# Own regions of sorted rows for each expert, places counted pair by pair, and scatters that begin in attention

**Profile.** One profiled execution on the slowest core, in us unless ns is written; L12 is line 12 of the kernel. 1 busy time (PEld: TensorE's weight loads), 2 busy tenths in 40 slices (PEclk: granted clock), 3 DMA queues, 4 the chain that ended last, 5 costly groups with the idle time before them and its releaser, 6 DMA issues.

```text
span 565.5 us, 10738 instructions
## 1 busy us (share of the span) xinstructions
PE 479.8 (85%) x3472; PEld 361.6 (64%) x3473; DVE 320.1 (57%) x760; ACT 221.8 (39%) x371; POOL 234.0 (41%) x400
## 2 busy tenths in 40 slices
PE   3757999999999899978999904999999999999800
PEld 3434555556465555555665603999999999999800
DVE  6377868778776663677455411454444454444437
ACT  3213665666666567533434301333333333333100
POOL 8404305455472323105777771244333334444310
PEclk9965999999999999998999966999999999999965
DMA  3835321374657102084111135667777777776267
GB/s 99 245 135 185 114 86 37 112 152 118 182 112 179 47 23 93 20 305 137 57 52 47 61 112 194 232 247 279 275 270 277 266 270 259 276 269 255 91 216 243
DMA packets 54917, 93.75 MB, mean 166 GB/s; under 512 B 6827, under 2 KB 31314, under 8 KB 54738
## 3 DMA queue, kind: packets, MB, share of 16 engines
q1 hardware_dynamic: 42758, 69.35, 34.6%
q0 software_dynamic: 6016, 14.31, 9.8%
q10 hardware_dynamic: 6112, 9.71, 5.2%
HBM read 21.98 MB, written 16.40 MB: 68 GB/s over the span
## 4 chain that ended last, share of the span: by engine, by line
PE 60%; POOL 13%; DVE 11%; issue 6%; DMA 4%; ACT 2%; ACTq 1%; SPq 0%; POOLq 0%; DVEq 0%
PE ps_b L1726 12%; POOL rows_sorted L624 11%; PE ps_mx L1698 10%; PE ps_s L1698 10%; PE ps_o L1482 8%; PE ps_mx L1432 4%; DVE mx L714 4%; PE ps_s L1463 2%; DMA KS<-split_k_lo 2%; PE ps_o L1690 2%; PE ps_b L1506 1%; PE ps_a L1407 1%; PE ps_a L1531 1%; PE ps_b L1495 1%; DVE y_in L1143 1%
## 5 line engine op out<-in xcount | busy, mean ns | idle before, releaser
L645 POOL DMA_INDIRECT results<-x_all x76 | 72.7, 957 | 126.1 <-DVE x_all L1107 114.5
L1340 ACT ACTIVATE act_g<-ps_mx 128x512 f32<-128x512 f32 x76 | 45.5, 598 | 113.3 <-PE ps_mx L1698 112.5
L1101 DVE TENSOR_TENSOR hid<-act_g,ps_s 128x512 f32<-128x512 f32 x76 | 52.3, 688 | 63.8 <-PE ps_s L1698 63.8
L714 DVE TENSOR_REDUCE mx<-ps_mx 128x4 f32<-128x1024 f32 x60 | 73.1, 1218 | 23.2 <-PE ps_mx L1432 23.2
L1192 ACT ACTIVATE probs<-ps_s 128x1024 f32<-128x1024 f32 x64 | 65.5, 1024 | 45.8 <-PE ps_s L1463 45.3
L624 POOL DMA_INDIRECT rows_sorted<-x_all,pos x64 | 62.6, 978 | 34.5 <-issue 18.6
L1726 PE MATMUL ps_b<-w_down,hid 128*128 x608 | 74.2, 275 | 0.9 <-DVE x_all L1107 0.9
L1698 PE MATMUL ps_mx<-rowsT,h2T 128*128 128x256 f32 x456 | 71.0, 291 | 2.3 <-DVE rowsT L1094 2.1
L1726 PEld LDWEIGHTS ps_b<-w_down,hid 128*128 128x128 f32 x608 | 70.9, 192 | 1.1 <-issue 1.1
L1482 PE MATMUL ps_o<-probs,V 128*32 128x256 f32 x512 | 69.8, 393 | 0.0
L1698 PE MATMUL ps_s<-rowsT,h2T 128*128 128x256 f32 x456 | 67.6, 284 | 0.0
(11 more groups left out here) (249 smaller groups left out, 699.8 us busy)
## 6 DMA issues: line engine op xcount, KB each, us to landing
h2T<-w_gate SPq DMA_DIRECT2D x38, 512.0 KB, 3.0
h2T<-w_up SPq DMA_DIRECT2D x38, 512.0 KB, 3.9
x_all<-rows_sorted SPq DMA_DIRECT2D x38, 130.0 KB, 2.3
rows_sorted<-pad_row POOLq DMA_DIRECT2D x4, 1216.0 KB, 11.2
QS<-split_q_hi SPq DMA_DIRECT2D x14, 256.0 KB
KS<-split_k_hi SPq DMA_DIRECT2D x14, 256.0 KB
x<-in_L_attn_x_dram SPq DMA_DIRECT2D x1, 2048.0 KB, 8.3
h2T<-h2c SPq DMA_DIRECT2D x8, 256.0 KB, 3.2
```

The costliest lines, as they stand in the source:

```text
L645: pool.indirect_dma_start(results, bass.IndirectOffsetOnAxis(ap=rows_in[k][:, m, ID_COL:ID_COL + 1].bitcast(U32), axis=0), y_rows[k][:, m, ...
L714: dve.tensor_reduce(mx[h][:, c // 2, :].rearrange("p (e g) -> p e g", e=2)[:, :, 2 * (c % 2):2 * (c % 2) + 2], bank, AX.X, ALU.max)\
L1101: dve.tensor_tensor(hid[par][:, 2 * h:2 * h + 2, :].rearrange("p c t -> p (c t)"), act_g[h][:, :], up_ps[h], ALU.mult)\
L1340: act.activation(act_g[h][:, :], gate_ps[h], ACT.Silu).then_inc(s["silu_done"], 1)
```

**Starting point.**

| what | before |
|---|---|
| median of 3 runs | 564.78 us (564.04 to 566.48) |
| profiled execution | 567.24 us, span 565.5 us |
| TensorE (PE) busy | 479.8 us, 85% |
| VectorE (DVE) busy | 320.1 us, 57% |
| ScalarE (ACT) busy | 221.8 us, 39% |
| GpSimd (POOL) busy | 234.0 us, 41% |
| chain that ended last: PE, POOL, DVE | 60%, 13%, 11% |
| sorted-row scatters, POOL, 64 | 62.6 us busy, 978 ns each |

**Task.**

```python
h = layernorm(x) * (1 + ca) + sa
x = x + ga * attention(h)                 # 16 sequences, 8 heads of 16
h = layernorm(x) * (1 + cb) + sb          # 4096 tokens
logits = h @ router_w.T                   # 7 experts
top_vals, top_idx = top_k(logits, 2)
top_w = softmax(top_vals)
combine = sum(one_hot(top_idx, 7) * top_w[..., None], axis=1)
routed = swiglu(h, w_gate, w_up, w_down)  # per expert 128 -> 512 -> 128
mixed = einsum("end,ne->nd", routed, combine)
x = x + gb * (mixed + swiglu(h, sw_gate, sw_up, sw_down))
```

**Modification.**

`rows_sorted` is no longer packed: each expert has a region of 4096 + 256 rows, so that a token's place needs only the counts of the pairs before it. Ranks, choices, weights and places of pair p - 3 are worked out in the slots of pair p, on VectorE, ScalarE and TensorE, and the places are finished in slot 0 of the next pair. GpSimd scatters pair p - 4 in pair p, ahead of and behind `normalise`. The tail does pair 4's scatter and then pairs 5 to 7. Padding rows are written behind each expert's last row by 7 DMAs once counts are known, in place of the filling of all rows in pairs 2 to 5. The experts' groups read their rows at a row number from a table.

```diff
 
+REGION = TOKENS + GROUP
+PAD_TILES = EXPERTS * GROUP_TILES
+SPARE_GROUPS = GROUPS - TOP * TOKENS // GROUP
+SPARE_TILES = SPARE_GROUPS * GROUP_TILES
+SORTED = EXPERTS * REGION + SPARE_GROUPS * GROUP
+DUMPS = (PAD_TILES + SPARE_TILES) * P
...
@@ -436,8 +455,14 @@
             keep_h2(Pair(3, 1))
 
             def load_rows(j, k):
-                sp.dma_start(rows_in[k], rows_sorted[bass.ds(j * GROUP, GROUP), :].rearrange("(m p) d -> p m d", p=P))\
+                row = sp.value_load(group_row[0:1, bass.ds(j, 1)], min_val=0, max_val=SORTED - GROUP)
+                sp.dma_start(rows_in[k], rows_sorted[bass.ds(row, GROUP), :].rearrange("(m p) d -> p m d", p=P))\
                   .then_inc(rows_loaded[k], DMA)
+
+            def pad_expert(e):
+                row = sp.value_load(pad_at[0:1, e:e + 1], min_val=0, max_val=EXPERTS * REGION - GROUP)
+                sp.dma_start(rows_sorted[bass.ds(row, GROUP), :].rearrange("(m p) d -> p m d", p=P),
+                             pad_tiles[:, GROUP_TILES * e:GROUP_TILES * e + GROUP_TILES, :]).then_inc(s["padded"], DMA)
 
             def expert(j):
                 return sp.value_load(group_expert[0:1, bass.ds(j, 1)], min_val=0, max_val=EXPERTS - 1)
...
             sp.wait_ge(s["table_done"], 1)
+            sp.wait_ge(s["pads_set"], 3)
+            for e in range(EXPERTS):
+                pad_expert(e)
             sp.wait_ge(s["w_low"], 2 * EXPERTS)
             sp.wait_ge(s["su_done"], PAIRS * CHUNKS)
             load_weights(0)
 
-            for h in range(2):
-                for k in range(TOP):
-                    sp.wait_ge(s[f"scattered{k}{h}"], DMA * TOK_TILES // 2)
+            for k in range(TOP):
+                sp.wait_ge(s[f"scattered{k}"], DMA * TOK_TILES)
+            sp.wait_ge(s["padded"], DMA * EXPERTS)
+            sp.wait_ge(s["pads_stored"], 2 * DMA)
             for k in range(2):
...
                 pool.wait_ge(s["tie_done"], p.no + 1)
                 pool.tensor_tensor(wins, wins, ties[:, :, :, :], ALU.add).then_inc(s["cmp_done"], 1)
 
-            def fill_rows(n):
-
-                tiles = GROUPS * GROUP_TILES // 4
-                place = rows_sorted[bass.ds(n * (tiles * P), tiles * P), :].rearrange("(n p) d -> p n d", p=P)
-                pool.dma_start(place[:, :, D:ROW], pad_columns[:, bass.ds(n * tiles, tiles), :]).then_inc(s["pads_stored"], DMA)
-                pool.dma_start(place[:, :, 0:D], pad_row[:, :].rearrange("p (u d) -> p u d", u=1).broadcast_to([P, tiles, D]))\
+            def fill_spare():
+
+                spare = rows_sorted[EXPERTS * REGION:SORTED, :].rearrange("(n p) d -> p n d", p=P)
+                pool.dma_start(spare[:, :, D:ROW], pad_columns[:, :, :]).then_inc(s["pads_stored"], DMA)
+                pool.dma_start(spare[:, :, 0:D], pad_row[:, :].rearrange("p (u d) -> p u d", u=1).broadcast_to([P, SPARE_TILES, D]))\
                     .then_inc(s["pads_stored"], DMA)
 
+            def scatter(k, i0, i1):
+
+                for n in range(TILES * i0, TILES * i1):
+                    pool.indirect_dma_start(rows_sorted, bass.IndirectOffsetOnAxis(ap=pos[:, k, n:n + 1], axis=0),
+                                            row_tile(n), None).then_inc(s[f"scattered{k}"], DMA)
+
+            cols = [0]
+
+            def second_columns(i0, i1):
+
+                pool.wait_ge(s["scattered0"], DMA * TILES * i1)
+                for h in range(2):
+                    pool.tensor_copy(column(i0, i1, h, ID_COL).bitcast(I32), of_tiles(ids[:, 1, :], i0, i1, h)).then_inc(s["cols_set"], 1)
+                    pool.tensor_copy(column(i0, i1, h, W_COL), of_tiles(top_w[1][:, :], i0, i1, h)).then_inc(s["cols_set"], 1)
+                cols[0] += 4
+                pool.wait_ge(s["cols_set"], cols[0])
+
+            def first_rows(i0, i1, n):
+
+                pool.wait_ge(s["consts2"], 14)
+                pool.wait_ge(s["h2t_copied"], i1)
+                pool.wait_ge(s["weights_set"], n)
+                pool.wait_ge(s["pos_done"], n)
+                scatter(0, i0, i1)
+
             def body(p):
+                q = p.no - 4
+                if q >= 0:
+                    first_rows(q, q + 1, q + 1)
                 if exists(p, 3):
                     normalise(p.at(3).no)
-                if 2 <= p.no < PAIRS - 2:
-                    pool.wait_ge(s["pads_set"], 2)
-                    fill_rows(p.no - 2)
+                if q >= 0:
+                    second_columns(q, q + 1)
+                    scatter(1, q, q + 1)
+                if p.no == 2:
+                    pool.wait_ge(s["pads_set"], 3)
+                    fill_spare()
                 if exists(p, -1):
                     normalise2(p.at(-1))
                 if exists(p, -2):
@@ -618,24 +686,12 @@
             compare(Pair(3, 0))
 
 
-            def scatter(k, h):
-                for n in range(TOK_TILES):
-                    if n % TILES // 2 == h:
-                        pool.indirect_dma_start(rows_sorted, bass.IndirectOffsetOnAxis(ap=pos[k][:, n:n + 1], axis=0),
-                                                row_tile(n), None).then_inc(s[f"scattered{k}{h}"], DMA)
-
-            pool.wait_ge(s["pads_stored"], 8 * DMA)
-            for h in range(2):
-                pool.wait_ge(s["cols_set"], 2 * h + 2)
-                scatter(0, h)
-
-            pool.wait_ge(s["table_done"], 1)
-            for h in range(2):
-
-                pool.wait_ge(s[f"scattered0{h}"], DMA * TOK_TILES // 2)
-                set_columns(pool, 1, h)
-                pool.wait_ge(s["cols_set"], 2 * h + 6)
-                scatter(1, h)
+            first_rows(EARLY - 1, EARLY, EARLY)
+            second_columns(EARLY - 1, EARLY)
+            scatter(1, EARLY - 1, EARLY)
+            first_rows(EARLY, PAIRS, EARLY + 1)
+            second_columns(EARLY, PAIRS)
+            scatter(1, EARLY, PAIRS)
 
...
+
+            def wait_steps():
+                dve.wait_ge(s["route_chain"], n_chain[0])
+
+            def rank_tiles(n0, n1):
+
+                step(dve.tensor_reduce(rank[:, n0:n1, :], beats[:, n0:n1, :, :], AX.X, ALU.add))
+
+            def pick(n0, n1, kept):
+
+                t = n1 - n0
+                wait_steps()
+                step(dve.tensor_scalar(kept[:, :, 1:1 + t], rank[:, n0:n1, :].rearrange("p t e -> p e t"), float(TOP) - 0.5, None, ALU.is_lt))
+                step(dve.tensor_tensor(picked[:, :, 0:t, :], rank[:, n0:n1, :].rearrange("p (u t) e -> p u t e", u=1).broadcast_to([P, TOP, t, EXPERTS]),
+                                  to_k[:, :].rearrange("p (k u v) -> p k u v", u=1, v=1).broadcast_to([P, TOP, t, EXPERTS]), ALU.is_equal))
+
+            def sum_picks(n, kept, to, mask):
+
+                wait_steps()
+                if n:
+                    dve.wait_ge(s["places_done"], n)
+                flat = [v[:, :, :].rearrange("p e t -> p (e t)") for v in (to, mask, kept)]
+                dve.tensor_tensor_scan(flat[0], flat[1], flat[2], 0.0, ALU.mult, ALU.add).then_inc(s["picks_summed"], 1)
+
+            def keep_sums(n):
+
+                dve.wait_ge(s["picks_summed"], n + 1)
+                dst = picks if n + 1 < EARLY else late_picks
+                step(dve.tensor_copy(dst[:, :, 0], picks_to[:, :, TILES]))
+
+            def top_gap(n, n0, n1):
+
+                t = n1 - n0
+                wait_steps()
+                lg = logits[:, n0:n1, :].rearrange("p (u t) e -> p u t e", u=1).broadcast_to([P, TOP, t, EXPERTS])
+                step(dve.tensor_tensor(prod[:, :, 0:t, :], picked[:, :, 0:t, :], lg, ALU.mult))
+                wait_steps()
+                step(dve.tensor_reduce(top_l[:, :, 0:t], prod[:, :, 0:t, :], AX.X, ALU.add))
+                wait_steps()
+                if n:
+                    dve.wait_ge(s["gap_exped"], n)
+                dve.tensor_tensor(gap[:, 0:t], top_l[:, 1, 0:t], top_l[:, 0, 0:t], ALU.subtract).then_inc(s["gap_done"], 1)
+
+            def weights(n, n0, n1):
+
+                t = n1 - n0
+                dve.wait_ge(s["gap_exped"], n + 1)
+                step(dve.tensor_scalar(gap_sum[:, 0:t], gap_exp[:, 0:t], 1.0, None, ALU.add))
+                wait_steps()
+                step(dve.reciprocal(top_w[0][:, n0:n1], gap_sum[:, 0:t]))
+                wait_steps()
+                dve.tensor_tensor(top_w[1][:, n0:n1], gap_exp[:, 0:t], top_w[0][:, n0:n1], ALU.mult)
+                for h in range(2):
+                    last = dve.tensor_copy(column(n0 // TILES, n1 // TILES, h, W_COL), of_tiles(top_w[0][:, :], n0 // TILES, n1 // TILES, h))
+                last.then_inc(s["weights_set"], 1)
+
+            def take_places(n, t):
+
+                dve.wait_ge(s["places_done"], n + 1)
+                base = region_lo[:, :].rearrange("p (u e) -> p u e", u=1).broadcast_to([P, t, EXPERTS])
+                dve.tensor_tensor(place[:, 0:t, :], ps_a[:, 0:EXPERTS * t].rearrange("p (e t) -> p t e", e=EXPERTS), base, ALU.add)\
+                   .then_inc(s["place_done"], 1)
+
```

(197 more changed lines are left out.)

20 lines of the change are left out of this document (4 added, 16 removed).

**Estimate beforehand.** TensorE was taken to bound attention and the shared expert, and the sorted-row scatters to hold up the routed experts. 564.8 + 20 + 2.5 - 17.5 - 3 = 566.8, plus 1 for clock dips: 568 us, 8 times in 10 between 560 and 574.

**Effect.** Run time went up by 2.4%.

The changed kernel is slower: 579.08 us (576.83 to 581.31) against 564.41 us (562.75 to 566.48) for the kernel before beside it, four runs each, a ratio of 1.024 (95% interval 1.019 to 1.029). Timed again later, it took 577.66 us against 565.25 us, a ratio of 1.021 (1.017 to 1.025).

What follows compares the result with a forecast made beforehand.

Steps and rivals of the forecast that it cites:

- The cause and its direction: Attention, slot 0 of pairs 3 to 7: VectorE newly waits for GpSimd's comparison, five stalls; slower by over 0.5%, chance 0.55.
- the term for the clock: TensorE behind the five stalls in attention: clock dips add 1 us in all, taking 566.8 to 568 us.
- The stalls' length: Attention's slot 0 boundaries, pairs 3 to 7: TensorE loses about 4 us at each of five stalls, 20 us.
- The routing work: VectorE in attention: some 19 small instructions per pair cost about 0.5 us a pair, 2.5 us.
- The gain: Ahead of the routed experts: scatters end near 297 and leave the path, TensorE's 19.9 us stand shrinks, 17.5 us gained.
- The side gains of 3 us: A clock that doesn't fall, a shorter routing chain and dropped fills: about 1 us each, the last only perhaps.
- the shorter routing chain: In the tail behind attention: a shorter chain of routing steps gains 1 us.
- a clock that doesn't fall: TensorE without the long stand ahead of the routed experts: its clock stays up, which gains about 1 us.
- the dropped filling of rows: In attention: the fills that the change drops gain perhaps 1 us.

**Why the prediction was wrong.**

The measured cause of the slower kernel is one wait. Attention works each pair of sequences in 8 slots. Each token's rank among the experts is now taken on VectorE in slot 0 of a pair, and waits there for GpSimd's comparison of tied logits, which stands in GpSimd's queue behind the 5.5 us normalisation of another pair. TensorE stood 3.0 to 3.7 us at each of five pair boundaries and then computed at a lower granted clock. With GpSimd's comparison put ahead of its normalisation and nothing else changed, the kernel took 550.6 us in place of 577.7 to 579.1 (in another session; in the traces the span fell from 575.5 to 549.6). With that wait alone added to the kernel before, the five pairs of attention that hold it took 135.0 us in place of 108.4 in the traces; by the medians beside it that kernel was 19.6 us slower than the kernel before (592.25 against 572.7).

- **The cause and its direction were forecast, and both were right.** The forecast had the wait, its place, its five repetitions and the slower outcome. It gave 568 us with a range of 560 to 574, and the time was 579.1, outside the range. Slower by over 0.5% had been given a chance of 0.55.
- **The step that failed is the term for the clock.** The forecast added 1 us for "clock dips after the stalls" in all. With the same 858 matmuls TensorE was busy 119.0 us with the stalls and 109.2 us without them: 9.8 us, about 2 us behind each stall. With 9.8 in place of 1 the forecast's own sum gives 576.6 us. In two more traces with the same stalls, one of the changed kernel and one with all its scatters in the tail, the busy time was 122.6 and 123.0 us, so the price of the clock ran up to 13.8 us. The granted clock was 1.00 during the first stand of 3.3 us and 0.57 in the 4 us behind it, a mix of the two levels 1.2 and 2.4 GHz, and the two products of q's projection took 1.68 us there and 1.12 us in the kernel without the stalls. The Trainium skill, "TensorE: Matmul & The Clock Gate", Part 1, says that the clock is gated by how busy the array has been, with two states, and that activity releases it; the traces agree, here five times in one kernel. The trace of the kernel before held a hint that I priced too low: in the 5 us behind its 19.9 us stand for the sorted rows the clock was 0.52.
- **The stalls' length was a little over-sized.** I put TensorE's loss at 4 us each, 20 us, until the maxima that VectorE takes behind the comparison were there. The five stalls cost 17.4 us of idle time, and what ended each was Z, written ahead of those maxima (16.5 us in five waits, against 1.5 us for the maxima). The Trainium skill, "Perfetto Trace Analysis", Tensor Engine Instruction, calls GpSimd and VectorE strict FIFO; the trace agrees: at the first stall the comparison's operands were there at 114.8, and it started at 119.55, right behind the normalisation.
- **The routing work cost about what was forecast, but on another engine.** I had 2.5 us for small instructions on VectorE. With the stalls gone, attention was 2.9 us longer than before (111.26 against 108.38). TensorE's busy time grew by 3.1 us (109.18 against 106.12), with 20 more matmuls for the places; so the cost fell on TensorE and not, as I had argued, on VectorE's small steps, which added 13.7 us of busy time there (87.05 against 73.39). That the size came out was luck.
- **The gain was forecast well.** I had 17.5 us for rows that no longer wait for the last scatter, and the tail, from the last logits to the experts' first row transposes, gave 16.9. With all scatters back in the tail it took 101.9 us in place of 85.5. The early scatters themselves, 33.8 us of GpSimd's time, did not lengthen attention (140.9 us without them, 138.5 and 141.0 with them).
- **The side gains of 3 us did not come.** The steps from the last logits to the end of the shared expert took 82.3 us in place of 82.5, so the shorter routing chain gave 0.2 us in place of 1. The experts' stage gave 0.4 us where a clock that doesn't fall was to give 1, and the clock did fall: behind the stand of 3.1 us that was left it was 0.73 over the next 4.6 us. I had put 1 us on the dropped filling of rows. One wait of TensorE for a DMA that copies keys, 1.8 us, did go, though nothing shows that the filling caused it, and a new wait of 1.5 us for the places took its room.
- **The sum against the spans.** 17.4 + 9.8 + 2.9 - 16.9 - 0.4 = 12.8 us, where the forecast had 3.0. Of the 9.8 us between the two 8.8 are the clock and 1.0 are the routing work and the tail; the stalls were put 2.6 us too high and the side gains 2.6 us too high, which cancelled by chance. The span grew by 10.0, since the head, the stretch ahead of the first logits, was 2.8 us shorter in that execution than in that of before. The medians of the first timing differ by 14.7: the profiled execution of the kernel before lay 2.8 us above its median, and that of the changed kernel 1.8 us below. The changed kernel's four runs fall into two at a mean granted clock of 0.932 and 0.935 (577.3 and 576.8 us) and two at 0.921 (581.3 and 580.9 us). The medians of the later timing differ by 12.4 us.

The kernel before took 572.7 us in one session and 564.4 and 565.3 in two others. Why is open; the mean granted clock of its runs was 0.922 to 0.931 in that session and 0.925 to 0.942 in the last. The ratio of 0.961 for the kernel with the comparison first belongs to that session; against the span of before it gains 15.9 us of 565.5, a ratio of 0.972.

**What to carry to other kernels.**

When work is moved into a stage where TensorE has no slack, look up for each new wait what stands ahead of its releaser in that engine's queue: here 5.5 us of unrelated normalisation turned a gain of 14.4 us (16.9 + 0.4 - 2.9) into a loss of 12.8, and the order of two calls on GpSimd gave it back. Price a stall of TensorE by its idle time plus the products at the lower clock behind it; here that was 3.5 us and another 2 to 3 us each. And judge the parts of such a change apart: the early scatters were free in these traces and worth 17 us, while the wait that came with counting pair by pair was not.

**What was unexpected of the hardware.**

In attention a stand of TensorE of 3.0 to 3.7 us came with a lower granted clock behind it each time (0.50 to 0.70 over the next 4 us in the first trace of the changed kernel), while a stand of 1.8 us in the kernel before left it at 1.00. So five short stalls cost 9.8 to 13.8 us of TensorE's busy time beyond the 15.6 to 17.4 us that it stood.

The length of the stand doesn't settle it. In the tail of the kernel before TensorE stood 3.75 us in both traces of that kernel. In the first the products behind it ran at a granted clock of 1.00 and 32 of them took 3.73 us; in the second, at a clock of 0.61 over 7.1 us, the same 32 took 5.61 us. A stand of 2.46 us later in the first trace was followed by 0.50 over 2 us, and the next 32 products took 5.26 us:

```profile
249.21 0.65 PE L1680 MATMUL ps_a<-chosen,before 128*128 128x224 f32 x2 [3.75 <-DVE chosen L1007]
...
250.07 3.73 PE L1634 MATMUL ps_s<-s_down,hid_s 128*128 128x128 f32 x32
...
257.99 5.26 PE L1634 MATMUL ps_s<-s_down,hid_s 128*128 128x128 f32 x32 [2.46 <-DVE hid_s L921]
```

```profile
246.98 1.11 PE L1680 MATMUL ps_a<-chosen,before 128*128 128x224 f32 x2 [3.75 <-DVE chosen L1007]
...
248.63 5.61 PE L1634 MATMUL ps_s<-s_down,hid_s 128*128 128x128 f32 x32
```

So the price per stall is a mean over several, and the products right behind one such stand can run at the full clock.
